# Two early x stores moved ahead of the transfers of q, and one hid add moved forward on GpSimd

**Trace summary.** The page is one execution under the profiler, slowest core; times in us unless marked ns, Lnnn a source line. Parts: engine busy times, 40 slices in busy tenths (PEclk is TensorE's granted clock), DMA queues, the critical chain, the costliest instruction groups (busy, mean ns, idle before and its releaser), DMA issues.

```text
span 372.4 us, 9533 instructions; the slowest of 8 cores (367.7 to 372.4 us)
## 1 busy us (share of the span) xinstructions
PE 338.1 (91%) x3729; PEld 285.1 (77%) x3729; DVE 288.3 (77%) x662; ACT 315.0 (85%) x563; POOL 298.2 (80%) x255
## 2 busy tenths in 40 slices
PE   6643289999989999999999999999999899999995
PEld 2312268887888888888888888888888788898994
DVE  4996058889887988889898989888888788878511
ACT  3671289999998999999999999999998999979723
POOL 3444098898998999898999999999999899977701
PEclk9896769999999999999999999999999999999999
DMA  5316746474846668474758485676748181232131
GB/s 126 115 43 197 171 77 166 68 128 127 150 132 108 187 79 218 73 175 107 132 128 145 141 124 176 92 208 79 206 78 176 18 147 27 49 80 29 33 59 56
DMA packets 29134, 43.12 MB, mean 116 GB/s; under 512 B 3232, under 2 KB 21024, under 8 KB 29088
## 3 DMA queue, kind: packets, MB, share of 16 engines
q0 software_dynamic: 4320, 15.73, 29.8%
q1 hardware_dynamic: 24624, 26.68, 24.5%
q10 hardware_dynamic: 144, 0.09, 0.1%
HBM read 16.40 MB, written 26.08 MB: 114 GB/s over the span
## 4 chain that ended last, share of the span: by engine, by line
PE 63%; DMA 14%; DVE 7%; ACT 6%; SPq 5%; issue 3%; POOL 2%; ACTq 0%; DVEq 0%; POOLq 0%
PE zpsums L391 20%; PE energy L360 11%; PE zpsums L387 7%; PE zpsums L389 7%; PE zpsums L388 7%; SPq L313 5%; DMA q_sta<-q_kept 4%; DMA q_kept<-q_parts 3%; DMA out_y<-hid 3%; DVE energy L584 3%; PE bank_a L454 3%; DMA out_y<-act_t 2%; ACT wide L804 2%; PE bank_a L446 2%; PE bank_b L438 1%
## 5 line engine op out<-in xcount | busy, mean ns | idle before, releaser
L584 DVE TENSOR_SCALAR_CACHE_REDUCE energy<-energy,nbeta 128x1024 f32<-128x1024 f32 x126 | 161.7, 1284 | 35.4 <-PE energy L360 35.4
L998 POOL TENSOR_TENSOR prob_pair<-wide,prob_pair 128x1024 bf16<-128x1024 f32 x75 | 159.4, 2138 | 10.6 <-ACT prob_pair L816 7.8
L387 PE MATMUL zpsums<-ut_hi,prob_pair 128*128 128x129 f16 x595 | 108.9, 222 | 3.4 <-issue 3.4
L388 PE MATMUL zpsums<-ut_lo,prob_pair 128*128 128x129 bf16 x595 | 108.9, 219 | 0.0
L389 PE MATMUL zpsums<-ut_hi,prob_pair 128*128 128x129 f16 x595 | 108.9, 220 | 0.0
L391 PE MATMUL zpsums<-ut,prob 128*128 128x129 f32 x762 | 108.3, 277 | 0.0
L391 PEld LDWEIGHTS zpsums<-ut,prob 128*128 128x128 f32 x762 | 100.5, 191 | 9.9
L360 PE MATMUL energy<-q_mov,q_sta 128*128 128x512 f16 x252 | 77.3, 391 | 19.8 <-DMA q_sta<-q_kept 8.1
L804 ACT ACTIVATE wide<-energy,nbias_up 128x1024 f32<-128x1024 f32 x75 | 83.5, 1113 | 8.5 <-DVE nbias_up L589 8.0
L816 ACT ACTIVATE prob_pair<-wide 128x1024 f16<-128x1024 f32 x60 | 63.6, 1061 | 0.1
L387 PEld LDWEIGHTS zpsums<-ut_hi,prob_pair 128*128 128x128 f16 x595 | 57.9, 97 | 6.6 <-issue 4.8
(11 more groups left out here) (169 smaller groups left out, 515.7 us busy)
## 6 DMA issues: line engine op xcount, KB each, us to landing
x_sb<-in_x SPq DMA_DIRECT2D x15, 512.0 KB, 5.7
out_y<-x_sb SPq DMA_DIRECT2D x15, 512.0 KB, 6.3
out_y<-hid POOLq DMA_DIRECT2D x15, 512.0 KB, 5.9
out_y<-act_t POOLq DMA_DIRECT2D x15, 512.0 KB, 6.4
q_mov<-q_kept SPq DMA_DIRECT2D x60, 64.0 KB, 4.4
q_sta<-q_kept SPq DMA_DIRECT2D x60, 64.0 KB, 3.9
q_kept<-q_parts SPq DMA_DIRECT2D x15, 128.0 KB, 2.6
x_sb<-in_x SPq DMA_DIRECT2D x2, 256.0 KB, 3.7
```

Of the source, the lines that this page charges most:

```text
L387: pe.matmul(z, hi, ut_hi[:, b % 2, n, :], start=(n == first), stop=False)
L388: pe.matmul(z, hi, ut_lo[:, b % 2, n, :], start=False, stop=False)
L584: lowest = dve.tensor_scalar(e_block(b, k)[:, :], e_block(b, k)[:, :], nbeta[:, :], None, ALU.mult, ALU.min, accum_out=nbias[:, k:k + 1])
L998: pool.tensor_tensor(prob_lo(b, n), wide[:, n, :], prob_hi(b, n), ALU.subtract).then_inc(pool_lo_done, 1)
```

**Starting point.**

| | before |
|---|---|
| median of 3 runs, us | 374.58 (372.19 to 375.07) |
| the profiled execution, us | 374.17 |
| its span on the slowest core, us | 372.4 |
| PE busy | 338.1 us (91%) |
| PE weight load busy | 285.1 us (77%) |
| DVE busy | 288.3 us (77%) |
| ACT busy | 315.0 us (85%) |
| POOL busy | 298.2 us (80%) |
| DRAM written / read | 26.08 / 16.40 MB |
| granted TensorE clock, 28 to 37 us and 37 to 47 us | 0.62 and 0.75 of full speed |
| PE busy after 75 us | 287.79 of 297.00 us |
| statistics of batch 1's x start | 12.52 us |
| first softmax of batch 1 starts (ACT) | 46.41 us |
| the two zpsums blocks between the energies of k = 1 and k = 2 end (PE) | 40.0 us |

**Computes.**

```python
h = jnp.maximum(_layernorm(x, axis=-1), 0.0)          # x: 128 batches of 128 x 1024
# per batch b, with adj (128 x 128) as both wv and wt:
x_q = jnp.einsum('dc,bcn->bnd', wq, h)                # wq: 32 x 128
x_k = jnp.einsum('dc,bcn->bdn', wq, h)
energy = jnp.einsum('bnd,bdm->bnm', x_q, x_k)         # 1024 x 1024
attn = jax.nn.softmax(energy, axis=-1)
attn = attn / (1e-9 + attn.sum(axis=1, keepdims=True))
x_v = jnp.einsum('dc,bcn->bdn', wv, h) + bv[None, :, None]
x_r = jnp.einsum('bdn,bnm->bdm', x_v, attn)
t = jnp.einsum('dc,bcn->bdn', wt, h - x_r) + bt[None, :, None]
t = (t - bn_mean[None, :, None]) * jax.lax.rsqrt(bn_var + 1e-5)[None, :, None]
t = t * gamma[None, :, None] + beta[None, :, None]
out = x + h + relu(t)
```

**Patch.** Ahead of its loop SyncE now waits for x of batch 1, and issues the stores of x of batches 0 and 1 there, in front of the transfers of q of batch 1. GpSimd issues the add of batch 0's hid right behind the low part of batch 1's hid, instead of behind the layer norm of batch 2. All transfers stay the same in number and size.

```diff
--- before.py
+++ after.py
@@ -317,12 +317,12 @@
                 sp.wait_ge(x_in[b % SLOTS], 16 * (b // SLOTS + 1))
                 sp.dma_start(out[b], x_sb[:, b % SLOTS, :]).then_inc(x_out[b % SLOTS], 16)
 
+            sp.wait_ge(x_in[1], 16)
+            copy_x(0)
+            copy_x(1)
             for c in range(B + 1):
                 if has(c + 1):
                     move_q(c + 1)
-                if c == 0:
-                    copy_x(0)
-                    copy_x(1)
                 if has(c) and has(c + SLOTS):
 
                     sp.wait_ge(hid_done, 2 * c + 2)
@@ -1033,6 +1033,7 @@
             pool.tensor_tensor(g_lo[:, :], g_f32[:, :], g_hi[:, :], ALU.subtract).then_inc(g_low_done, 1)
             layer_norm(1)
             low_hidden(1)
+            add_hidden(0)
             pool.wait_ge(limit_step, 4)
             pool.tensor_tensor(den_scale[:, :], neg_mu[:, :], kappa[:, :], ALU.mult).then_inc(scaled_done, 1)
             pool.tensor_tensor(c_scaled[:, :], c_row[:, :], kappa[:, :].to_broadcast([P, C]),
@@ -1045,7 +1046,6 @@
             assert steps[0] == WT_PARTS_DONE
             scale_u(0, 0)
             layer_norm(2)
-            add_hidden(0)
             add_hidden(1)
 
             for c in range(1, B):
```

**After the run.** The kernel now needs 2.7% less time.

The changed kernel takes 363.99 us (median of 4 runs) against 374.06 us for the kernel before beside it. Some executions, of both dies or of one, run at a lower granted clock whatever the kernel (407.92 us was one); comparisons leave them out. The ratio of the others is 0.9734, with a 95% interval of 0.971 to 0.9759: faster by 2.7%, about 10 us (9.0 to 10.8 by the interval).

A forecast was written before the change was run, and what follows sets the result against it. Between 31 and 50 us no engine was at its limit; ScalarE's 13.35 us wait for the hid buffer bound it. 9.2 us less about 1, and a little back, made about 8.5 us: 366.0 us forecast, range 362.0 to 370.0.

The forecast's parts named there:

- The stores in the quiet stretch: Stores of x issued once batch 1's x is in, meeting only the tail of the loads: landing before 21 us.
- the 13.3 us: ScalarE's wait for batch 0's hid buffer: it goes on at 30.8 instead of 44.14 us; not all stays.
- 9.2 us: TensorE, batch 1: energies of k = 2 follow two blocks of zpsums near 38.5 instead of at 47.66 us.
- The collision with q: Batch 0's add beside the transfers of q at 22 to 32 us: q_sta 0.5 to 2 us later.
- The strongest way to a slower kernel: x stores and add crowd out q, q_sta some 12 us later: 378 us; chance of slower by over 1% 0.02.
- The sum: Whole kernel: 9.2 us less about 1, and a little back, gives about 8.5 us gained.
- 9.2 less about 1: Gain at the energies of k = 2, less q_sta's delay by the add; stays, as TensorE is nearly full to the end.
- a little back: Unsized gain from TensorE idling for less time, whose clock fell to between 0.62 and 0.75.
- the early gain stays to the end: After the start, TensorE is nearly full to the end, so what is gained early stays.

The follow-up runs named there:

- 20 matmuls: Kernel before, with 20 matmuls of zeros on TensorE in its wait before the energies of k = 2 of batch 1: 373.83 us, ratio 1.0019.

**Why the prediction was right.**

In this part k counts the eight blocks of a batch's energies from 0, and q_kept and q_sta are the buffers, in DRAM and on the core, through which q of the next batch goes.

**Cause.** ScalarE's idle time of 13.35 us ahead of hid of batch 2, in which it waited for the add of batch 0's hid to land, was named as what would go, and it went: 31.02 us instead of 44.14. That this wait is the main cause is shown from the other side: with a third hid buffer and no transfer moved, the kernel took 366.3 and 368.0 us against 373.15 us. With the stores of x moved alone, ScalarE still idled 9.62 us and 370.79 us were measured; with the add moved alone, VectorE took over the wait (12.07 us) and 373.14 us were measured. With two hid buffers the change needs both of its parts: the add must be issued early, and what it waits for must have landed by then.

**The stores in the quiet stretch.** They were expected to land before 21 us. They were issued at 8.97 us and took about 6 us, and the add behind them left at 20.36 us without waiting. The add was to land at 26 to 31 us and landed at about 26.

**What of the 13.3 us stays.** The prediction said that TensorE would be in the way, with two blocks of zpsums between ScalarE and the energies of k = 2, and took 9.2 us there. k = 2 came at 40.03 us and not at 38.5, 7.6 us earlier than before. Of the miss of 1.5 us, 0.65 us is q, whose energies start later on the profiled core (32.79 for 32.14 us). The rest is the clock: the 32 matmuls of the two blocks took 5.5 us instead of 4.7 without idle time. The first 16 ran at TensorE's lower level of 1.2 GHz (granted clock 0.50 from 34.4 to 37.9 us) and took 3.4 us, the next 16 took 2.1. Before, only 8 of them ran mostly there; the 1.52 us of waiting for GpSimd's multiplication stood behind those 8, and the 24 others ran at 2.4 GHz (granted clock 0.61 from 33.8 to 35.6 us, and 1.00 from 37.05 to 40 us). So taking the 1.52 us out shortened the two blocks by only 0.65 us (6.20 to 5.55 us).

**The collision with q.** Half a microsecond to two were estimated. On the slowest cores 0.65 us came through: the q_kept store took 3.92 us instead of 1.70, beside the add, but SyncE's four issues of q_sta took 1.85 us instead of 3.52, and 0.34 us of the rest was there before the q_kept store (22.26 for 21.92 us). SyncE's timeline shows the issues, of the kernel before first and then of the changed one:

```profile
25.44 3.52 SPq L313 DMA_DIRECT2D q_sta<-q_kept  x4
```

```profile
28.03 1.85 SPq L313 DMA_DIRECT2D q_sta<-q_kept  x4
```

The 3.52 us is the longest of the eight cores before (1.85 to 3.52 us), so this pair of cores flatters the change. Over all eight, the first energies behind q_sta start at 32.0 to 33.5 us with the change and at 28.7 to 32.1 us before: 2.1 us later by the medians, the upper end of the estimate. That the early add is the cause was measured: with three hid buffers, the stores moved and the add left at its old place, the q_kept store took 1.7 to 1.8 us on the eight cores and the first energies started at 30.4 to 32.2 us; with the change the store took 3.75 to 4.98 us. The Trainium skill says in "DMA: Bandwidth & Descriptors", under "Issuing engines are not separate DMA queues", that transfers run on the same 16 DMA engines and interleave whichever engine started them. The trace agrees: GpSimd's add slowed SyncE's store of q to 3.92 us. The strongest way to a slower kernel, q_sta 12 us late, did not occur.

**The term that was mis-sized.** The sum ended at 8.5 us and about 10 were measured. It was taken at k = 2 and carried on as fixed, "9.2 less about 1", with only "a little back". But between k = 2 and k = 4 the kernel before lost 2.4 us more than the new one: 6.25 us against 3.86. Half of this lies between k = 2 and k = 3 (2.18 us against 0.97): there TensorE went at the pace of ScalarE, which had just come out of its own wait, while in the new kernel ScalarE was ahead. The other half lies between k = 3 and k = 4 (4.07 us against 2.89), where TensorE ran partly at its lower level (granted clock 0.70 from 49.8 to 53.9 us, against 1.00 in the new kernel; 16 matmuls took 2.53 us against 1.78). That this half is the clock is shown with 34 matmuls of zeros in the wait: the stretch from k = 3 to k = 4 then took 2.9 us on every core. Yet the time stayed at 373.23 us, with room for 1.0 us in its interval. So the gain was 7.6 us at k = 2 and 10.0 us at k = 4, where it stayed (by the medians of the cores 6.9 us, 9.5 us, and 9.0 us at the end), and the clock's part, about 1 us, is seen in the stretch but is not shown as a part of the 10.

The sum came out near because two of its errors cancel, and that is luck: k = 2 gained 7.6 us (6.9 by the median of the cores) and not the 8.2 that are 9.2 less 1, and the 2.4 us behind it were not in the sum but for "a little back".

**That the early gain stays to the end** was right: on the earliest, the median and the latest core ScalarE's hid starts 9 to 10 us earlier at batch 3 and 9 to 10 us earlier at batch 15.

The main cause, outright: the change frees the hid buffer that ScalarE stood 13.35 us for at the start of the pipeline. About 10 of these microseconds reach the end: TensorE, which had been busy for 287.79 of the last 297 us, had its work shifted by just that. The early stores also keep 1 MB out of the crowd of transfers after 30 us: with three hid buffers, moving them as well brought 366.3 and 368.0 us down to 362.46 us, and GpSimd's stand before batch 2's add went from up to 7.43 to at most 3.5 us. The early add, in turn, is needed only to free the buffer, and makes q about 2 us late.

**What to carry to other kernels.**

A wait of an engine for a buffer is often a wait for a chain of transfers that started it; move the head of the chain, and check that each in-order queue on the way is free of it, or the wait reappears elsewhere at the same length. If one more buffer fits, it tells at once whether the wait is the cause, and what stands behind it; here three buffers and the early stores, without the early add, took 362.46 us. An engine that was idle comes back behind: the engines after it gain again over the next steps, so read the gain where both kernels are in step, and not at the first instruction behind the wait. Read it on all cores too: the slowest core of one profile against the slowest of another showed q 0.65 us late where the medians show 2.1.

**What was unexpected of the hardware.**

- A DRAM-accumulating transfer of 512 KB took 10.14 us beside another such add, a load and a store of x, and 5.5 us when it was issued at 20.36 us beside the store of q; a store of x beside two such adds and a load took 12.37 us, and 4.28 us beside another store of x and the last transfers of q.
- A store of q of 128 KB on SyncE's queue took 1.7 to 1.8 us with no add beside it and 3.75 to 4.98 us beside one such add of GpSimd.
- 20 matmuls (4.48 us at full clock), 3.61 us of idle time behind them, and the energies of k = 2 at full clock (0.61 us) were followed by energies of k = 3 at 1.2 GHz (1.03 us; granted clock 0.50 from 49.5 to 53 us). The Trainium skill tells of this in "TensorE: Matmul & The Clock Gate", section "HAM oscillation — how this bites in real kernels": waits between bursts throw TensorE back to the low level. The trace agrees, with 1.03 against 0.61 us, though here the low level came only behind the first two matmuls after the wait. Keeping it busy restored the speed, and still the kernel took as long.
